# First attention's scores in four quarters of the array, with key copies masked for eight heads instead of sixteen

## The edit

The scores' matmuls use 64 rows instead of 128: the upper row group holds heads 0 to 7 and makes the first bank, the lower one heads 8 to 15 and makes the second. A tile is still four matmuls, 512 wide, but each now takes a quarter of the array. A copy of the keys keeps one head in each row group, so there are 8 copies instead of 16. VectorE makes 3 of them for a half of the tokens (7 and 6 before), ScalarE 2 (2 and 4 before), GpSimd 3 (7 and 6 before). The key memory shrinks to what the experts' buffers need, which lie over it, and the mask of heads has 8 columns.

```diff
-        key_memory = sb("key_memory", [P, H * TOK])
-        kblock = key_memory[:, :].rearrange("p (h t) -> p h t", t=TOK)
+        key_memory = sb("key_memory", [P, (7 * R + RING) * ST])
+        kblock = key_memory[:, 0:HP * TOK].rearrange("p (h t) -> p h t", t=TOK)
...
-        BY_DVE, BY_ACT, BY_POOL = (range(0, 4), range(4, 7), range(0, 3), range(3, 6)), \
-            (range(7, 8), range(8, 9), range(6, 8), range(8, 10)), (range(9, 13), range(13, H), range(10, 13), range(13, H))
+        BY_DVE, BY_ACT, BY_POOL = (range(0, 2), range(2, 3), range(0, 2), range(2, 3)), \
+            (range(3, 4), range(4, 5), range(3, 4), range(4, 5)), (range(5, 6), range(6, HP), range(5, 6), range(6, HP))
...
-                for hf in range(2):
-                    for b in range(2):
-                        at = slice(i * TILE + b * S, i * TILE + (b + 1) * S)
-                        last = pe.matmul(s_ps[b * S:(b + 1) * S, hf * ST:(hf + 1) * ST], q_all[:, at],
-                                         kblock[:, hf * HP:(hf + 1) * HP, at], start=True, stop=True, tile_position=(0, b * S))
+                for b in range(2):
+                    at = slice(i * TILE + b * S, i * TILE + (b + 1) * S)
+                    for hf in range(2):
+                        rows = slice(hf * S, (hf + 1) * S)
+                        last = pe.matmul(s_ps[b * S:(b + 1) * S, hf * ST:(hf + 1) * ST], q_all[rows, at],
+                                         kblock[rows, :, at], start=True, stop=True, tile_position=(hf * S, b * S))
...
-    head = np.arange(P)[:, None] // HD == np.arange(H)[None, :]
+    head = np.arange(P)[:, None] // HD % (H // 2) == np.arange(H // 2)[None, :]
```

More of the change, by code:

```diff
@@ L195, in first_layer @@
         TERMS = 64
-        project_w, bqs = sb("project_w", [P, 5 * P + 3 + H + D + 2]), sb("bqs", [P, 1])
+        project_w, bqs = sb("project_w", [P, 5 * P + 3 + HP + D + 2]), sb("bqs", [P, 1])
         ident, wq, wk, wv, wo = (project_w[:, n * P:(n + 1) * P] for n in range(5))
         bq, bk, bv = (project_w[:, 5 * P + n:5 * P + n + 1] for n in range(3))
-        head_mask = project_w[:, 5 * P + 3:5 * P + 3 + H]
+        head_mask = project_w[:, 5 * P + 3:5 * P + 3 + HP]
         x, q_all, vblock, scored, e, bias = kept.x, early.q_all, early.vblock, early.scored, early.e, early.bias
@@ L227, in first_layer @@
         quarters, of_query, of_key = tpms[:, 2 * HH:2 * HH + 2], tpms[:, 2 * HH + 2:2 * HH + 2 + S], tpms[:, 2 * HH + 2 + S:2 * HH + 2 + 2 * S]
-        thr, tmp = (project_w[:, 5 * P + 3 + H + D + n:5 * P + 3 + H + D + n + 1] for n in range(2))
+        thr, tmp = (project_w[:, 5 * P + 3 + HP + D + n:5 * P + 3 + HP + D + n + 1] for n in range(2))
         angles, turns, pair = sb("angles", [P, 2, HH]), sb("turns", [P, 2, HH]), sb("pair", [P, HH])
         inv_t, bound, least, warm = (sb(n, [P, 1]) for n in ("inv_t", "bound", "least", "warm"))
-        bv_wide, brow, bo = sb("bv_wide", [P, P]), sb("brow", [P, D]), project_w[:, 5 * P + 3 + H:5 * P + 3 + H + D]
+        bv_wide, brow, bo = sb("bv_wide", [P, P]), sb("brow", [P, D]), project_w[:, 5 * P + 3 + HP:5 * P + 3 + HP + D]
         r_memory = sb("r_memory", [P, 2 * ST])
```

## The computation

```python
Q = (x @ Wq + bq).reshape(B, L, nh, hd).transpose(0, 2, 1, 3)
K = (x @ Wk + bk).reshape(B, L, nh, hd).transpose(0, 2, 1, 3)
V = (x @ Wv + bv).reshape(B, L, nh, hd).transpose(0, 2, 1, 3)
scores = jnp.einsum('bhqd,bhkd->bhqk', Q, K) / scale
mask = _tpms_mask(L, phase, threshold, temperature)
scores = scores + TPMS_WEIGHT * jnp.log(mask + 1e-06)[None]
attn = jax.nn.softmax(scores, axis=-1)
out = jnp.einsum('bhqk,bhkd->bhqd', attn, V)
```

## Where the time went without the edit

| what | value |
|---|---|
| median of 3 runs | 422.03 us (420.21 to 430.92) |
| the profiled execution | 420.7 us, span of its slowest core 418.9 us |
| busy over the span | PE 86%, DVE 75%, ACT 53%, POOL 49% |
| scores of the first attention (L523) | first at 22.15 us, last at 61.49 us, 17.8 us busy |
| 0 to 90 us: PE busy by stretch | 15 to 22 us: 3.73; 27 to 33: 4.83; 39 to 45: 3.34; 57 to 65: 6.98 |
| 57 to 65 us: DVE busy | 7.29 of 8 us |

### Its profile

How to read it: one execution, slowest core, us unless ns; L and a number is a source line. 1 busy time by engine, 2 the same in 40 slices (tenths; PEclk the granted TensorE clock), 3 DMA queues, 4 the chain that set the end, 5 groups by cost and what they waited for, 6 DMA issues and landing times.

```text
span 418.9 us, 8105 instructions; the slowest of 8 cores (415.2 to 418.9 us)
## 1 busy us (share of the span) xinstructions
PE 359.2 (86%) x2888; PEld 289.0 (69%) x2888; DVE 314.7 (75%) x639; ACT 221.9 (53%) x430; POOL 204.8 (49%) x268
## 2 busy tenths in 40 slices
PE   1787697696797997977988988998999999999995
PEld 0333456565586776766877767887987888888884
DVE  4769779659899999965898656978987447765454
ACT  3826656458585677663446973633565555222220
POOL 4648649734397567662866851753873131000000
PEclk9989998689898999998999999999999999999999
DMA  7400000320000000006200000300020110000000
GB/s 170 155 2 1 2 3 0 133 67 0 2 1 2 1 0 2 1 2 223 82 2 2 3 0 2 104 0 2 2 100 2 50 52 1 2 0 2 27 0 25
DMA packets 4601, 12.82 MB, mean 31 GB/s; under 512 B 1289, under 2 KB 1426, under 8 KB 4434
## 3 DMA queue, kind: packets, MB, share of 16 engines
q1 hardware_dynamic: 4562, 12.32, 9.3%
HBM read 11.79 MB, written 0.52 MB: 29 GB/s over the span
## 4 chain that ended last, share of the span: by engine, by line
PE 33%; DVE 13%; issue 4%; POOL 3%; ACT 2%; DVEq 0%; POOLq 0%; ACTq 0%
PE two_bank L1632 6%; PE two_bank L43 5%; PE two_bank L45 5%; PE two_bank L44 5%; PE two_bank L1582 3%; PE two_bank L1532 2%; DVE two_scored L1685 1%; PE two_bank L1546 1%; PE two_bank L1557 1%; DVE two_ptx_low L1775 1%; DVE two_scored L1758 1%; POOL two_scored L1312 1%; DVE two_top L1687 1%; PE two_bank L1420 1%; DVE two_feed_memory L177 1%
## 5 line engine op out<-in xcount | busy, mean ns | idle before, releaser
L43 PE MATMUL one_bank<-kept_xnT_high,one_up_high 128*128 128x512 f32 x72 | 32.0, 444 | 12.9 <-DVE one_key_memory L831 11.8
L2009 ACT ACTIVATE kept_qT<-two_bank 128x512 f32<-128x512 f32 x32 | 19.0, 597 | 45.3 <-PE two_bank L45 45.3
L1835 DVE TENSOR_TENSOR kept_qT<-two_bank,kept_qT 128x512 f32<-128x512 f32 x32 | 21.8, 690 | 22.0 <-PE two_bank L45 19.8
L432 POOL TENSOR_TENSOR one_key_memory<-one_key_memory 128x512 f32<-128x512 f32 x17 | 22.5, 1325 | 24.0 <-DVE one_key_memory L843 21.7
L1031 ACT ACTIVATE one_key_memory<-one_bank,one_up_b 128x512 f32<-128x512 f32 x36 | 24.6, 691 | 17.8 <-PE one_bank L45 12.0
L1632 PEld LDWEIGHTS two_bank<-two_key_memory,kept_qT 128*128 128x128 f32 x256 | 30.6, 192 | 1.4 <-issue 0.3
L1632 PE MATMUL two_bank<-two_key_memory,kept_qT 128*128 128x128 f32 x256 | 31.2, 276 | 0.2 <-DVE kept_x L1848 0.2
L831 DVE SCALAR_TENSOR_TENSOR one_key_memory<-one_bank,one_up_b,one_key_memory 128x512 f32<-128x512 f32 x36 | 25.5, 742 | 7.4 <-PE one_bank L45 5.5
L44 PE MATMUL one_bank<-kept_xnT_low,one_up_high 128*128 128x512 f32 x72 | 30.6, 425 | 0.0
L45 PE MATMUL one_bank<-kept_xnT_high,one_up_low 128*128 128x512 f32 x72 | 30.5, 423 | 0.0
L43 PEld LDWEIGHTS one_bank<-kept_xnT_high,one_up_high 128*128 128x128 f32 x72 | 14.8, 205 | 18.1 <-issue 13.0
(11 more groups left out here) (342 smaller groups left out, 1060.3 us busy)
## 6 DMA issues: line engine op xcount, KB each, us to landing
one_up<-in_up SPq DMA_DIRECT2D x3, 768.0 KB, 8.7
two_ao_memory<-in_up SPq DMA_DIRECT2D x4, 512.0 KB, 4.6
two_key_memory<-in_down SPq DMA_DIRECT2D x1, 1024.0 KB, 4.7
one_down_memory<-in_down SPq DMA_DIRECT2D x1, 576.0 KB, 5.7
kept_x<-in_x SPq DMA_DIRECT2D x2, 256.0 KB, 5.9
one_r_memory<-in_ctxT SPq DMA_DIRECT2D x1, 512.0 KB, 8.0
two_causal<-in_causal SPq DMA_DIRECT2D x1, 512.0 KB, 5.2
two_feed_memory<-in_ctx SPq DMA_DIRECT2D x1, 512.0 KB, 6.4
```

The costliest lines, as they stand in the source:

```text
L43: pe.matmul(out, w_high, m_high, start=True, stop=False)
L432: pool.tensor_tensor(hidden[:, m % R, :], gated[:, m % R, :], prod[:, m % R, 1, :], ALU.mult).then_inc(hidden_ready, 1)
L1835: dve.tensor_tensor(hidden[:, m % RING, hf, :], bank[:, H_BANK + 2 * hf + 1, :], first[:, m % RING, hf, :], ALU.mult)\
L2009: act.activation(first[:, m % RING, hf, :], bank[:, H_BANK + 2 * hf, :], ACT.Silu).then_inc(first_ready, 1)
```

## Expected

VectorE was taken to set the pace in most tiles of the first attention, TensorE in some. Savings of 1.5 + 2.4 + 3.5 = 7.4 us, less 0.4 for queueing, gave 422.0 - 7.0 = 415.0 us, 8 in 10 between 410.5 and 420.0.

## Timing with the edit

Faster: a run takes 0.86% less time than it did.

The changed kernel takes 417.2 us (median of 8 runs, 416.18 to 418.94), the kernel before 420.94 us beside it: a ratio of 0.9914, with a 95% interval of 0.9891 to 0.9938. That is 3.7 us less, where 7.0 us were forecast. The profiled execution took 418.29 us. Ratios, intervals and the spans and clocks over several runs leave out the runs in which the cores of one die as a group were slower than the others (one of these eight, one of 25 of the kernel before, two of ten with six fillers).

What follows compares the result with a forecast made beforehand.

Steps and rivals of the forecast that it cites:

- within 2%: Whole kernel: the changed time lies within 2% of the time before, chance 0.67.
- An earlier start, 1.5 us: Key copies before the first scores: with GpSimd making three, ScalarE ends last at 20.4 us; start about 1.5 us sooner.
- Three fewer copies in VectorE's queue between tiles, 2.4 us: Second half's key copies in the first attention: three fewer of six, mean 867 ns, save about 2.4 us on the path.
- A tile's scores in about 1.0 us: First attention's scores on TensorE: four quarters run at once, about 1.0 us a tile at full clock instead of about 2.2.
- 3.5 us less waiting of VectorE for scores: First attention: VectorE waited 6.7 us for scores' matmuls in four tiles; about half, 3.5 us, should go.
- Everything behind shifts together: After the first attention: the 7.4 us saved come before a point where all later work shifts together; 0.4 taken off.
- The clock in the attention: TensorE, with less to do, has its clock lowered longer, attention matmuls stretch; about 423 us, no gain; no separate chance given.

Runs made afterwards that it cites:

- six fillers: The changed kernel plus six matmuls of no use to the result, 368 wide, where TensorE idles between 26 and 36 us; ratio 0.9929 to the kernel before.

## Afterwards

### Why the prediction was half right

The main cause of the measured 0.9914 is the halving of the key copies. With eight copies and the old matmuls of 128 rows the kernel took 0.9920 of the time before (its scores add head h to head h+8, so they are not the reference's; sizes and waits are the same); with the quarters and the old 16 copies it took 0.9994. The quarters added nothing that the time shows. The forecast was 415.0 us, 7.0 us below the 422.0 us then known; measured were 417.2 us, 3.7 us below the 420.94 us of the kernel before. The direction, "within 2%" and the range of 410.5 to 420.0 held; the gain was about half.

- **An earlier start, 1.5 us: right.** The forecast had ScalarE's copies end the wait at about 20.4 us instead of GpSimd's at 21.9. The scores began at 20.44 us on core 0, where they had begun at 22.15, and at 19.9 to 20.9 on the others (21.4 to 22.8 before).
- **Three fewer copies in VectorE's queue between tiles, 2.4 us: right on average, and on no core.** The six copies took 4.9 to 5.0 us on every core; the three took 1.63 us on two cores of the changed kernel and 3.35 on six. With the copies alone halved, the stretch from these copies to the last tile of scores went from 25.2 us on a core with no low clock to 22.1 us with the short copies and 23.7 us with the long ones, which is 3.1 or 1.5 us less. With the start, forecast at 3.9 us together, the copies alone took the fastest core from 415.2 to 410.9 us, 4.3 us, and the slowest from 418.8 to 414.6 us.
- **A tile's scores in about 1.0 us: right.** They take 1.09 us at the full clock, which shows four quarters at once. The 2.2 us that the forecast had for a tile before was too long: it came from a core with low stretches, and without them eight tiles took 15.4 us, 1.9 each. The Trainium skill (TensorEngine Tiling (Array Packing), Tiling Modes) lists 64 by 64 as four independent tiles, and the trace agrees.
- **3.5 us less waiting of VectorE for scores: this step failed, and it is most of the missed half.** It took half of 6.7 us that core 0 had waited. First, that core was no fair sample: it had two low stretches of 3.4 us before 57 us, and core 2, with none, waited 3.6 us. Second, with the copies halved the wait was 6.1 us with the old matmuls and 3.8 us with quarters, at the full clock, so 2.3 us could go; 1.6 us of it came out at the end of the fastest core (410.9 to 409.3). Third, on the slowest core nothing came out (414.6 with the copies alone, 415.0 with both), and the slowest core is the metric.
- **"Everything behind shifts together": this step failed on three cores of eight, the slowest among them.** From the start of the experts to the end all cores before took 335.7 to 336.3 us. After the change five took 335.8 to 336.0 us and three 338.0 to 338.3 us. On core 6, one of the three, the granted clock from 110 to 200 us was 0.91 instead of 0.96 and VectorE was busy for 75.4 us instead of 79.7. In the profiled executions the slowest core was 5.0 us ahead at the start of the experts (83.2 to 78.2 us) and only 2.4 us at the end. The quarters are not the cause: with the copies alone halved, six of eight cores had this loss. It came on 19 of 40 cores in the five kernels with eight copies and on none of 24 in the three with sixteen, also not where quarters had lowered the clock before. What in the halving of the copies brings it is open.
- **The clock in the attention.** The forecast had named the clock as the strongest danger, and priced the likeliest case without it. With shorter scores TensorE of core 6 was busy for 3.96 of 9 us from 27 to 36 us (6.79 on a core of the kernel before); its granted clock then fell to 0.50, 1.2 GHz, for some 10 us. Core 0, busy for 4.18 us there, kept the full clock. The mean granted clock went from 0.964 to 0.949, and 22 of 56 core runs had less than 0.954, where one of 192 had before. Within the changed kernel cores at 0.961 to 0.970 took 409.5 us on average, and those at 0.935 to 0.942 took 414.6 us; such a low mean can hold the late loss too. The time is the slowest of eight, so it takes the unlucky core.
- **That less work brings the low clock in the attention** is shown by three kernels. Quarters with all 16 copies, where the tiles hardly come sooner, had 14.5 us a core at 1.2 GHz between 15 and 57 us (2.6 before). The copies alone had 0.4 us. Issuing each quarter twice had 0.0 us, a clock of 0.963 and a ratio of 0.9917: twice the work for the scores cost no time that can be measured.
- The Trainium skill (TensorE: Matmul & The Clock Gate, Part 1) says that a hardware block sets the array's clock by how busy the array has lately been. The traces agree in the main: 0.87 and then 0.50 on core 6 after the thin stretch, and no low clock before 57 us on any core when the quarters were issued twice. Why core 0, as little busy, kept its clock no run shows.
- **What stays open.** Six useless matmuls in the idle slots took most of the low stretches away and brought the middle core from 412.1 to 410.8 us, but a core with 2.30 us of idle time at its start still fell, and the ratio was 0.9929. With ten it was 0.9881, with an interval of 0.9835 to 0.9927 that holds the ratio of the changed kernel. So it is shown that the quarters bring the low clock, and that with them the fastest core is 1.6 us shorter. Three things stand between that and the slowest core: the low clock in the attention, VectorE's copies at 3.35 instead of 1.63 us, and the 2 us lost among the experts. Their shares were not tested one by one. Of the spread between the cores, which grew from 3.7 to 7.2 us in the profiled executions, 3.7 us before and 4.9 us after stood at the start of the experts, so most of the growth came behind the attention.

### What to carry to other kernels

Price a shorter wait from a core at full clock, and look at every core before it: the one with the longest wait may owe it to its clock. Look at every core after the change too, and at the time behind the changed part: that everything behind shifts together is a claim to be read from a trace. Where several cores run and the slowest counts, shortening TensorE's work in a stretch where it already idles can lower its clock and hand the gain back; taking work off the engine that sets the pace, here the copies on VectorE and those that hold up the start, kept its gain. Test such a change in halves, and once with the removed work put back in the new form.

### What the runs showed of the hardware

- TensorE's clock fell although it had no long idle time: on core 6 the longest idle gaps from 27 to 36 us were 1.62 and 1.72 us, between matmul groups of about 1 us.
- Useless work can be free or better: ten matmuls of 368 columns added to the changed kernel left the fastest core at 408.9 us (409.3 without) and the middle one at 410.2 us (412.1 without).
- Eight cores with one program had in one execution from 0 to 10.2 us at 1.2 GHz before 57 us, and their spans spread over 7.2 us (3.7 us before the change).
- The same three VectorE copies took 1.63 us on some cores and 3.35 on others, with the clock full on both. On a core with the short ones GpSimd's next subtraction began 1.3 us after the start of these copies, on one with the long ones 1.0 us after it; what decides is not tested.
